# Fused pre-norm attention and mixture-of-experts block: the seventh shared half moved from ahead of the expert items into their first turn

## The chip, the cores and the metric

One Trainium2 chip, one core. The metric is the device time of one launch in microseconds (us); lower is better. The kernel before was timed in three runs.

## What is computed

Sixteen sequences of 256 tokens, 128 channels, float32. First a linear attention with 16 heads behind a layer norm, then a feed-forward block behind a second layer norm. The block's second half is what matters here, cut to its core:

```python
x = x + attention(layernorm(x))            # elu + 1 features, wo, bias
z = layernorm(x)                           # 4096 tokens x 128
logits = z @ router_w.T                    # 16 experts
top_vals, top_idx = top_k(logits, 2); gates = sigmoid(top_vals)
moe    = sum over the 2 chosen experts of gate * ((silu(z @ G_e) * (z @ U_e)) @ D_e)
shared = (silu(z @ SG.T) * (z @ SU.T)) @ SD.T        # hidden size 256, every token
out = x + moe + shared
```

## The kernel before, in words

**Stages.** The 4096 tokens are worked in eight quads of 512 for attention, second norm, router and ranks. GpSimd (POOL) scatters each token's normed row, twice, to the memory of its expert (`routed`, L383). Then tables are made of which 128 rows form an item and of which expert it is. There are at most 79 items; the program runs TURNS = 5 turns of BODY = 16 items, 80 in all. Turn 0 is written out as `body(0, True)`; turns 1 to 4 are a loop over `body(it, False)`. At the end the result rows, scattered to memory by POOL (`results`, L400), are read back by SyncE (SP) and summed by VectorE (DVE) in `total` and `total_half`, and written out.

**An item** goes through all engines as a pipeline. SP loads its 128 rows (`XS`, L354, L359 and L343). TensorE (PE) transposes them (L1180) and, for the item three before, the hidden values (L1183); ScalarE (ACT) copies both from PSUM (L498); PE multiplies by gate and up weights (L1189); ACT takes the silu (L502), DVE the product (L830); PE multiplies by the down weights (L1197); DVE adds it into `Y` (L838) and the row number (L843, which raises `s_acc`). POOL waits on `s_acc` ahead of its scatters.

**The shared expert** is worked in HALVES = 16 halves of 256 tokens. A half is: gate and up matmuls (PE), silu (ACT), product (DVE), down matmuls (PE), addition into `X1` (DVE). They are spread over three places. AHEAD = 7 of them run ahead of the items, while the last scatters run (`shared_gu` L1005, `shared` L508, `shared_h` L849, `shared_d` L1015, `shared_add` L854). PIECES = 4 are cut into steps within turns 1 to 4: gate matmuls after items 1 and 2 of the turn (L1204), silu at 3 (L529), up matmuls at 5 and 6 (L1204), product at 8 (L934), down matmuls at 10 and 11 (L1209), addition at 13 (L940). The last five follow the items.

**Order and waits.** Every engine runs its own program in the order written; semaphores hold it. Two rotating buffers for silu and product (`sh_s`, `sh_h`) and PSUM banks picked by `i % 3` (`banks_of`) set how far the halves ahead overlap. The last three halves ahead have their down result in banks of their own (`down_bank`), and DVE adds them together at the end of the stage.

**What starts the items.** SP loads the rows of items 0 and 1 once quads 0 to 6 have been scattered (L348 and L349), or, where they need it, once quad 7 has been too (L353). It then reads 14 entries of the table into registers (the read is recorded at L302), waits until the padding (L356) and all scatters (L357) have landed, and issues 14 loads (L359). PE reads 20 entries of the table at the start of each turn (L302 too), DVE 16. At item 2 PE waits for that item's load (L1177), and everything later in PE's program is behind that wait. Item 4 of turn 0 also waits until all the additions of the halves ahead are done (L1224), as down results of items share their banks.

Of the kernel before, what the change touches and what calls it, by code (L numbers as in the profile page):

```python
# [31 lines left out]
TURNS = -(-MAX_ITEMS // BODY)  # L32
ITEMS = TURNS * BODY
HALF = 2 * P
HALVES = TOKENS // HALF
AHEAD = 7
PIECES = TURNS - 1
WIDE = HALF
AFTER = AHEAD + PIECES * WIDE // HALF
LATE = AHEAD + PIECES - AFTER  # L40
WLEAD, YLEAD = 4, 5
# [2 lines left out]
FIRST = 2  # L44
DONE_FIRST = 16
DUE = {3: (0,), 2: (1,), 1: (2, 3)}
PARTS = 3
PAD_ROWS = 8
YROW = D + 2
# [25 lines left out]
def preln_block(nc, x, w_att, bo, w_ffn, consts, tokid, out):  # L75
# [17 lines left out]
    with ExitStack() as ctx:  # L93
        def sb(name, shape, dt=F32):
            return ctx.enter_context(nc.sbuf_tensor(name, shape, dt))
# [4 lines left out]
        def sem(name):  # L100
            return ctx.enter_context(nc.semaphore(name))
# [7 lines left out]
        X1 = sb("X1", [P, NQ * QTOK])  # L109
        ZT = sb("ZT", [P, NQ * QTOK])  # L110
# [3 lines left out]
        TOK = sb("TOK", [P, NQ * QUAD * TOP_K], U32)  # L114
        bo_row = sb("bo_row", [PARTS, D])
        bo_rest = sb("bo_rest", [PARTS, 2, D])
        bo_part = sb("bo_part", [PARTS, PARTS, D], BF16)
        bo_sum = sb("bo_sum", [PARTS, 2, D], BF16)
        bo_parts = sb("bo_parts", [PARTS, D], BF16)
        ones = sb("ones", [P, P], BF16)  # L120
# [97 lines left out]
        def banks_of(i):  # L218

            return early[i % 3] if i < AHEAD else late[(i - AFTER) % 2]  # L220

        def down_bank(i):

            if AHEAD - 3 <= i < AHEAD:
                return early[i % 3][0 if i % 3 == 0 else 1][:, 0:2 * D]
            return banks_of(i)[0][:, 0:2 * D] if i == HALVES - 1 else pSD

        def count_of(i):

            return i if i < AHEAD else i + LATE  # L230

        def place(i):

            return i % 2 if i < AHEAD else (i - AFTER + 1) % 2

# [37 lines left out]
        h_gu, h_silu, h_h, h_d, h_add = sem("h_gu"), sem("h_silu"), sem("h_h"), sem("h_d"), sem("h_add")  # L273
        h_up = sem("h_up")
# [25 lines left out]
        def values(eng, row, most):  # L300

            return nc.values_load_multi_w_load_instructions(  # L302
                row, engines=(eng.engine,), min_val=0, max_val=most,
                skip_runtime_bounds_check_because="the table is clamped where it is made")[1]
# [5 lines left out]
        def _(sp):  # L310
            for q in range(NQ):
                sp.dma_start(quad(X, q).rearrange("p (b f) -> p b f", b=SPQ), x_v[q]).then_inc(s_x[q], 16)
                if q == 2:
                    sp.dma_start(bo_row[:, :], bo.to_broadcast([PARTS, D])).then_inc(s_bo, 16)
            sp.dma_start(WF[:, :], w_ffn).then_inc(s_wf, 16)
# [90 lines left out]
        def _(act):  # L406
# [88 lines left out]
            def item_t(n, j, rows=True, hid=True):  # L495
                a, b = (0 if rows else 1), (2 if hid else 1)
                act.wait_ge(s_T, n + 1)
                nc.scalar.copy(xhT[:, j % 2, a:b, :], pXH[j % 2][:, a:b, :]).then_inc(s_xhT, 1)  # L498

            def silu(n, j):  # L500
                act.wait_ge(s_gu, n + 1)
                nc.scalar.activation(sg[:, j % 2, :], pGU[j % 2][:, 0:EXP_DIM], ACT.Silu).then_inc(s_silu, 1)  # L502
# [16 lines left out]
            def body(it, first):  # L519
                for j in range(BODY):  # L520
                    n = it * BODY + j
                    item_t(n, j, hid=not (first and j < 3))
                    if not (first and j < 1):
                        silu(n - 1, (j - 1) % BODY)
                    if not first and j == 3:

                        act.wait_ge(h_gu, it + AHEAD)
                        act.wait_ge(h_h, it + (AHEAD - 1))
                        nc.scalar.activation(sh_s[0][:, 0:2 * WIDE], piece[:, 0:2 * WIDE], ACT.Silu).then_inc(h_silu, 1)  # L529

            body(0, True)
# [22 lines left out]
        def _(dve):  # L554
# [273 lines left out]
            def hidden(n, j):  # L828
                dve.wait_ge(s_silu, n + 1)
                nc.vector.tensor_tensor(h[:, j % 2, :], pGU[j % 2][:, EXP_DIM:2 * EXP_DIM], sg[:, j % 2, :],  # L830
                                        ALU.mult).then_inc(s_h, 1)

            def gather(n, j, y):

                dve.wait_ge(s_D, n + 1)
                wait(dve, s_y, n)
                part = Y[:, bass.ds(y, D)]
                nc.vector.scalar_tensor_tensor(part, pY[j % 2], XS[:, j, D + 1:D + 2], part, ALU.mult, ALU.add).then_inc(s_y, 1)  # L838

            def gather_row(n, j, y):  # L840
                wait(dve, s_acc, n)
                index = Y[:, D:].bitcast(U32)[:, bass.ds(y, 1)]
                nc.vector.tensor_tensor(index, XS[:, j, D:D + 1], index, ALU.add).then_inc(s_acc, 1)  # L843
# [75 lines left out]
            def body(it, first):  # L919
                y = values(dve, table[0:1, T_Y, bass.ds(it * BODY, BODY)], BLOCKS * YROW)  # L920
                for j in range(BODY):
                    n = it * BODY + j
                    if not (first and j < YLEAD):
                        gather(n - YLEAD, (j - YLEAD) % BODY, y[j])
                    if not (first and j < 2):
                        hidden(n - 2, (j - 2) % BODY)
                    if not (first and j < YLEAD):
                        gather_row(n - YLEAD, (j - YLEAD) % BODY, y[j])
                    if not first and j == 8:

                        dve.wait_ge(h_up, it)
                        dve.wait_ge(h_silu, it + AHEAD)
                        dve.wait_ge(h_d, it + (AHEAD - 1))
                        nc.vector.tensor_tensor(sh_h[0][:, 0:2 * WIDE], piece[:, 0:2 * WIDE], sh_s[0][:, 0:2 * WIDE],  # L934
                                                ALU.mult).then_inc(h_h, 1)
                    if not first and j == 13:

                        dve.wait_ge(h_d, it + AHEAD)
                        x1 = X1[:, bass.ds(it * WIDE + (AHEAD * HALF - WIDE), WIDE)]
                        nc.vector.tensor_tensor(x1, pSD[:, 0:WIDE], x1, ALU.add).then_inc(h_add, 1)  # L940

            body(0, True)
# [28 lines left out]
            for i in range(AFTER, HALVES):  # L971
                shared_h(i)
                if i > AFTER:
                    shared_add(i - 1)
                for q in DUE.get(HALVES - i, ()):
                    total(q)
# [8 lines left out]
        def _(pe):  # L985
# [214 lines left out]
            def experts(it, count):  # L1200
                return values(pe, table[0:1, T_EXP, bass.ds(it * BODY, count)], (EXPERTS - 1) * F_EXP)

            def piece_gu(it, f, w0):
                return nc.tensor.matmul(piece[:, f * WIDE:(f + 1) * WIDE], WF[:, w0 + f * P:w0 + (f + 1) * P],  # L1204
                                        ZT[:, bass.ds(it * WIDE + (AHEAD * HALF - WIDE), WIDE)], start=True, stop=True)

            def piece_d(t):
                for f in range(2):
# [4 lines left out]
            def body(it, first):  # L1213

                w = experts(it, BODY + WLEAD)
                for j in range(BODY):
                    n = it * BODY + j


                    transposes(n, it, j, hid=not (first and j < 3))  # L1220
                    if not (first and j < 1):
                        gate_up(n - 1, (j - 1) % BODY, w[j + 3])
                    if first and j == 4:
                        pe.wait_ge(h_add, AHEAD)  # L1224
                    if not (first and j < 4):
                        down(n - 4, (j - 4) % BODY, w[j])
                    if not first and j == 1:
                        pe.wait_ge(h_h, it + (AHEAD - 1))
                        piece_gu(it, 0, F_SG)
                    if not first and j == 2:  # L1230
                        piece_gu(it, 1, F_SG).then_inc(h_gu, 1)
                    if not first and j == 5:
                        pe.wait_ge(h_silu, it + AHEAD)
                        piece_gu(it, 0, F_SU)
                    if not first and j == 6:
                        piece_gu(it, 1, F_SU).then_inc(h_up, 1)
                    if not first and j == 10:
                        pe.wait_ge(h_h, it + AHEAD)
                        pe.wait_ge(h_add, it + (AHEAD - 1))
                        for t in range(WIDE // P - 1):  # L1240
                            piece_d(t)
                    if not first and j == 11:
                        piece_d(WIDE // P - 1).then_inc(h_d, 1)


# [5 lines left out]
            for t in range(QUAD):  # L1251
                i = nc.tensor.matmul(pZ[0:1, 256:256 + EXPERTS], ones[:, 0:1], chosen_all[:, t, :],
                                     start=(t == 0), stop=(t == QUAD - 1))
            for t in range(QUAD):
                i = nc.tensor.matmul(pZ[0:1, 272:272 + EXPERTS], ones[:, 0:1], chosen[:, t, :],
                                     start=(t == 0), stop=(t == QUAD - 1))
# [4 lines left out]
                             start=True, stop=True).then_inc(t_end, 1)  # L1261
# [4 lines left out]
                             start=True, stop=False)  # L1266
            nc.tensor.matmul(pZ[:, 0:EXPERTS], top_b[:, :], CN[0:EXPERTS, C_ONE:C_ONE + EXPERTS], start=False, stop=True)
            nc.tensor.matmul(pZ[:, 2 * EXPERTS:3 * EXPERTS], cnt_e[:, :], CN[0:EXPERTS, C_ONE:C_ONE + EXPERTS],
                             start=True, stop=True).then_inc(t_cum, 1)
# [84 lines left out]
```

## Time and profile before

| what | us |
|---|---|
| median of 3 runs (lowest, highest) | 240.56 (239.77, 241.37) |
| profiled execution, its own time | 241.09 |
| its span, first to last instruction | 239.2 |
| PE busy, of the span | 211.9 |
| DVE busy | 162.1 |
| ACT busy | 128.2 |
| POOL busy | 123.3 |

The rows come from one profiled execution. Its own time is 1.9 us above its span, which is what lies ahead of the first and behind the last instruction. Busy shares are averages over stages with different limits, so they bound nothing by themselves. PE is matmul work, PEld weight loads beside it. A name with a q behind it (SPq, POOLq) is the engine's sequencer: register reads, waits and the issue of transfers. Buffer names are those of the memory, which several stages share: `attT` is the items' `xhT`, `att` their `sg` and `h`, `rq` and `eq` are `sh_s[0]` and `sh_h[0]`, `rk` and `ek` are `sh_s[1]` and `sh_h[1]`.

### The profile page before, as it was taken

The numbers are of one execution on the slowest core, as the hardware profiler recorded it, in microseconds if no ns is written. First come the engines' busy times: TensorE is split into PE (matmuls) and PEld (weight loads), VectorE is DVE, ScalarE is ACT, GpSimd is POOL, SyncE is SP. The second block draws the span as 40 slices with busy tenths as digits, with TensorE's granted clock in tenths as the row PEclk, the third lists the DMA queues.
The fourth block names the chain that finished last, engine by engine and source line by source line (L and its number), as shares of the span: only waits on it lengthen the run. The fifth ranks groups of instructions, "written<-read, shape, count | busy, mean of one in ns | idle before, by whom it ended". The sixth has DMA issues, their size and how long they took to land.

```text
span 239.2 us, 5386 instructions
## 1 busy us (share of the span) xinstructions
PE 211.9 (89%) x1334; PEld 172.5 (72%) x1335; DVE 162.1 (68%) x759; ACT 128.2 (54%) x341; POOL 123.3 (52%) x132
## 2 busy tenths in 40 slices
PE   5989999999999989899969899899979979989920
PEld 2566777777777776468949788888968969968910
DVE  4696899989889858377316556556646645662796
ACT  2678898798695442511127665555646546542200
POOL 0000005777777777777604766757657656774000
PEclk9999999999999999999979999999999999999985
DMA  7999996211111111149334534433433433111998
GB/s 226 412 403 146 222 360 206 66 55 45 60 56 45 60 58 56 45 133 150 85 80 112 149 91 113 113 98 97 113 89 99 116 84 88 55 47 50 363 388 295
DMA packets 26842, 33.06 MB, mean 138 GB/s; under 512 B 4531, under 2 KB 21046, under 8 KB 26694
## 3 DMA queue, kind: packets, MB, share of 16 engines
q1 hardware_dynamic: 18934, 21.16, 31.2%
q0 software_dynamic: 4096, 8.46, 11.1%
q10 hardware_dynamic: 3792, 3.21, 4.9%
q8 instruction: 8, 0.13, 0.2%
q14 instruction: 12, 0.10, 0.1%
HBM read 15.74 MB, written 12.75 MB: 119 GB/s over the span
## 4 chain that ended last, share of the span: by engine, by line
PE 45%; issue 13%; DVE 12%; POOL 10%; DMA 8%; ACT 8%; SPq 2%; POOLq 1%; DVEq 0%; ACTq 0%
POOL routed L383 10%; PE pZ L1189 8%; PE pQ L1189 7%; PE pKVN L1045 4%; PE pN L1197 4%; PE pKVN L1197 4%; DMA routed<-ZB,ROWS 3%; PE pKVN L1204 3%; PE pT L1180 2%; PE pT L1183 2%; PE pN L1096 2%; PE pN L1183 2%; PE pN L1180 2%; PE pKV L1035 2%; DVE X L958 2%
## 5 line engine op out<-in xcount | busy, mean ns | idle before, releaser
L383 POOL DMA_INDIRECT routed<-ZB,ROWS x64 | 61.7, 964 | 56.8 <-DVE ROWS L711 37.9
L400 POOL DMA_INDIRECT results<-Y x64 | 61.4, 959 | 38.2 <-DVE Y L843 23.1
L838 DVE SCALAR_TENSOR_TENSOR Y<-pN,XS,Y 128x128 f32 x40 | 14.0, 351 | 19.8 <-PE pN L1197 13.3
L498 ACT COPY attT<-pT 128x256 f32<-128x256 f32 (+1 forms) x42 | 15.2, 363 | 21.9 <-PE pT L1183 17.0
L1189 PE MATMUL pZ<-WF,attT 128*128 x80 | 25.6, 402 | 0.0
L1189 PE MATMUL pQ<-WF,attT 128*128 x80 | 25.2, 398 | 0.3 <-ACT attT L498 0.3
L838 DVE SCALAR_TENSOR_TENSOR Y<-pKVN,XS,Y 128x128 f32 x40 | 14.0, 350 | 17.0 <-PE pKVN L1197 16.8
L498 ACT COPY attT<-pN 128x256 f32<-128x256 f32 (+1 forms) x41 | 15.1, 367 | 11.8 <-PE pN L1183 11.3
L1180 PE MATMUL pT<-CN,XS 128*128 128x128 f32 x40 | 11.5, 287 | 6.5 <-issue 5.5
L1197 PEld LDWEIGHTS pN<-WF,attT 128*128 128x128 f32 x80 | 15.0, 190 | 2.4 <-issue 0.4
L1197 PEld LDWEIGHTS pKVN<-WF,attT 128*128 128x128 f32 x80 | 15.1, 190 | 2.1
L1197 PE MATMUL pN<-WF,attT 128*128 x80 | 15.6, 276 | 0.2 <-ACT attT L498 0.2
L1045 PE MATMUL pKVN<-WA,XNT 128*128 128x256 f32 x64 | 15.6, 387 | 0.0
L1197 PE MATMUL pKVN<-WF,attT 128*128 x80 | 15.5, 275 | 0.0
L426 ACT ACTIVATE XN<-X,a_rs 128x128 f32<-128x128 f32 x32 | 13.2, 483 | 2.6 <-DVE a_rs L594 2.6
L989 PE MATMUL pZ<-ones 128*128 128x512 bf16 x39 | 11.2, 435 | 2.8 <-DVE V L560 2.8
L502 ACT ACTIVATE att<-pQ 128x128 f32<-128x128 f32 x40 | 11.1, 278 | 4.5 <-PE pQ L1189 2.7
L502 ACT ACTIVATE att<-pZ 128x128 f32<-128x128 f32 x40 | 11.2, 280 | 4.2 <-PE pZ L1189 2.2
L830 DVE TENSOR_TENSOR att<-pQ,att 128x128 f32<-128x128 f32 x40 | 11.2, 281 | 2.9 <-ACT att L502 2.9
L1189 PEld LDWEIGHTS pQ<-WF,attT 128*128 128x128 f32 x80 | 12.3, 194 | 1.1 <-issue 0.6
L1045 PEld LDWEIGHTS pKVN<-WA,XNT 128*128 128x128 f32 x64 | 11.6, 190 | 1.9 <-ACT XNT L441 0.5
L1189 PEld LDWEIGHTS pZ<-WF,attT 128*128 128x128 f32 x80 | 12.4, 196 | 0.5
(192 smaller groups left out, 514.2 us busy)
## 6 DMA issues: line engine op xcount, KB each, us to landing
XS<-routed SPq DMA_DIRECT2D x80, 65.0 KB, 1.9
Y<-pad SPq DMA_DIRECT2D x1, 4160.0 KB, 25.2
WF<-w_ffn SPq DMA_DIRECT2D x1, 3456.0 KB, 14.5
ZB<-results SPq DMA_DIRECT2D x6, 512.0 KB, 5.9
X<-x SPq DMA_DIRECT2D x8, 256.0 KB, 5.2
routed<-pad SPq DMA_DIRECT2D x25, 65.0 KB, 13.0
out<-X ACTq DMA_DIRECT2D x6, 256.0 KB, 5.1
routed<-ZB,ROWS POOLq DMA_INDIRECT x64, 2.3
```

What stands on the lines that cost most here:

```text
L383: nc.gpsimd.indirect_dma_start(routed, bass.IndirectOffsetOnAxis(ap=ROWS[:, q, t, k:k + 1], axis=0), Z[:, q, t, k, :], None).then_inc(scat ...
L400: nc.gpsimd.indirect_dma_start(results, bass.IndirectOffsetOnAxis(ap=Y[:, b * YROW + D:b * YROW + D + 1].bitcast(U32), axis=0), Y[:, b * Y ...
L426: i = nc.scalar.activation(XN[:, q % 2, t, :], X[:, bass.ds(q * QTOK + t * D, D)], ACT.Identity, bias=a_rs[:, 5, bass.ds(q * QUAD + t, 1)] ...
L498: nc.scalar.copy(xhT[:, j % 2, a:b, :], pXH[j % 2][:, a:b, :]).then_inc(s_xhT, 1)
L502: nc.scalar.activation(sg[:, j % 2, :], pGU[j % 2][:, 0:EXP_DIM], ACT.Silu).then_inc(s_silu, 1)
L830: nc.vector.tensor_tensor(h[:, j % 2, :], pGU[j % 2][:, EXP_DIM:2 * EXP_DIM], sg[:, j % 2, :], ALU.mult).then_inc(s_h, 1)
L838: nc.vector.scalar_tensor_tensor(part, pY[j % 2], XS[:, j, D + 1:D + 2], part, ALU.mult, ALU.add).then_inc(s_y, 1)
L989: nc.tensor.matmul(bank[:, :], ones[:, :], ones[:, :].unsqueeze(1).to_broadcast([P, QUAD, P]), start=True, stop=True)
L1045: i = nc.tensor.matmul(pKVN[:, t, :], XNT[:, q % 2, t * P:(t + 1) * P], WA[:, W_KV:W_KV + 2 * D], start=True, stop=True)
L1180: i = nc.tensor.transpose(pXH[j % 2][:, 0, :], XS[:, j, 0:D], ident)
L1189: nc.tensor.matmul(pGU[j % 2][:, 0:2 * EXP_DIM], xhT[:, j % 2, 0, :], WF[:, bass.ds(w, 2 * EXP_DIM)], start=True, stop=True).then_inc(s_gu, 1)
L1197: nc.tensor.matmul(pY[j % 2], xhT[:, (j + 3) % 2, 1, :], WF[:, 2 * EXP_DIM:][:, bass.ds(w, D)], start=True, stop=True).then_inc(s_D, 1)
```

## The change

AHEAD goes from 7 to 6 and PIECES from 4 to 5, so that the seventh half becomes a piece like those of turns 1 to 4, within turn 0. AFTER stays 11, so the five halves behind the items stay as they are. The steps of a piece get their places from a table: the second number of each pair holds in turn 0, the first in turns 1 to 4, where the places are the old ones. All the counts that the semaphores wait for move with it.

```diff
-AHEAD = 7
-PIECES = TURNS - 1
+AHEAD = 6
+PIECES = TURNS
+SLOTS = {"gate": (1, 5), "silu": (3, 7), "up": (5, 9), "product": (8, 11), "down": (10, 13), "add": (13, 15)}
...
# ScalarE, body(it, first)
-                    if not first and j == 3:
-                        act.wait_ge(h_gu, it + AHEAD)
-                        act.wait_ge(h_h, it + (AHEAD - 1))
+                    if j == SLOTS["silu"][first]:
+                        act.wait_ge(h_gu, it + (AHEAD + 1))
+                        act.wait_ge(h_h, it + AHEAD)
                         nc.scalar.activation(sh_s[0][:, 0:2 * WIDE], piece[:, 0:2 * WIDE], ACT.Silu).then_inc(h_silu, 1)
...
# VectorE, body(it, first)
-                    if not first and j == 8:
-                        dve.wait_ge(h_up, it)
-                        dve.wait_ge(h_silu, it + AHEAD)
-                        dve.wait_ge(h_d, it + (AHEAD - 1))
+                    if j == SLOTS["product"][first]:
+                        dve.wait_ge(h_up, it + 1)
+                        dve.wait_ge(h_silu, it + (AHEAD + 1))
+                        dve.wait_ge(h_d, it + AHEAD)
                         nc.vector.tensor_tensor(sh_h[0][:, 0:2 * WIDE], piece[:, 0:2 * WIDE], sh_s[0][:, 0:2 * WIDE],
                                                 ALU.mult).then_inc(h_h, 1)
-                    if not first and j == 13:
-                        dve.wait_ge(h_d, it + AHEAD)
-                        x1 = X1[:, bass.ds(it * WIDE + (AHEAD * HALF - WIDE), WIDE)]
+                    if j == SLOTS["add"][first]:
+                        dve.wait_ge(h_d, it + (AHEAD + 1))
+                        x1 = X1[:, bass.ds(it * WIDE + AHEAD * HALF, WIDE)]
                         nc.vector.tensor_tensor(x1, pSD[:, 0:WIDE], x1, ALU.add).then_inc(h_add, 1)
...
# TensorE, body(it, first)
-                    if not first and j == 1:
-                        pe.wait_ge(h_h, it + (AHEAD - 1))
+                    at = {step: SLOTS[step][first] for step in SLOTS}
+                    if j == at["gate"]:
+                        pe.wait_ge(h_h, it + AHEAD)
                         piece_gu(it, 0, F_SG)
-                    if not first and j == 2:
+                    if j == at["gate"] + 1:
                         piece_gu(it, 1, F_SG).then_inc(h_gu, 1)
-                    if not first and j == 5:
-                        pe.wait_ge(h_silu, it + AHEAD)
+                    if j == at["up"]:
+                        pe.wait_ge(h_silu, it + (AHEAD + 1))
                         piece_gu(it, 0, F_SU)
-                    if not first and j == 6:
+                    if j == at["up"] + 1:
                         piece_gu(it, 1, F_SU).then_inc(h_up, 1)
-                    if not first and j == 10:
-                        pe.wait_ge(h_h, it + AHEAD)
-                        pe.wait_ge(h_add, it + (AHEAD - 1))
+                    if j == at["down"]:
+                        pe.wait_ge(h_h, it + (AHEAD + 1))
+                        pe.wait_ge(h_add, it + AHEAD)
                         for t in range(WIDE // P - 1):
                             piece_d(t)
-                    if not first and j == 11:
+                    if j == at["down"] + 1:
                         piece_d(WIDE // P - 1).then_inc(h_d, 1)
```

## Rows read from the trace of the kernel before

**Rows 1.** The page, busy tenths in 40 slices of the span: TensorE and its granted clock.
```profile
PE   5989999999999989899969899899979979989920
PEclk9999999999999999999979999999999999999985
```

**Rows 2.** Windows: length, busy us of PE, PEld, DVE, ACT, POOL, granted clock, DMA.
```profile
119.82:122.93 3.11, 1.11 (x4) 0.50 (x5) 0.72 (x2) 0.71 (x3) 0.00 (x0) 0.94 0.20 43
122.93:126.53 3.60, 3.60 (x13) 2.97 (x14) 0.58 (x2) 1.59 (x6) 0.00 (x0) 0.58 0.60 125
...
137.35:156.10 18.75, 17.51 (x113) 15.70 (x113) 10.66 (x50) 10.69 (x33) 12.94 (x14) 1.00 0.41 109
...
174.85:193.75 18.90, 17.53 (x113) 15.72 (x113) 10.68 (x50) 10.69 (x33) 12.19 (x13) 1.00 0.38 101
```

**Rows 3.** Chain of waits into the items (start us, us, what).
```profile
107.86 7.75 DMA routed<-ZB,ROWS
...
117.28 3.07 SPq L302
...
121.02 1.87 DMA XS<-routed
...
122.93 0.48 PE pT L1180
```

**Rows 4.** Timeline, end of the stage ahead and first items: start us, us, what, idle before.
```profile
115.03 0.60 PE L1005 MATMUL pKVN<-ZT,WF 128*128 128x256 f32 x2
...
116.31 0.91 SPq L354 DMA_DIRECT2D XS<-routed  x2
...
116.75 1.05 PE L1015 MATMUL pKVN<-WF,eq 128*128 128x128 f32 x8
...
117.97 0.96 POOL L383 DMA_INDIRECT routed<-ZB,ROWS  x1 [0.31 <-issue]
...
118.66 1.16 PE L1015 MATMUL pKVN<-WF,eq 128*128 128x128 f32 x8
...
120.42 0.30 PE L1180 MATMUL pT<-CN,XS 128*128 128x128 f32 x1 [0.60 <-issue]
```

**Rows 5.** Timeline of TensorE, first transposes of items 6 and 15 of turn 0 and of turn 1's first two.
```profile
127.40 0.27 PE L1180 MATMUL pT<-CN,XS 128*128 128x128 f32 x1
...
135.28 0.27 PE L1180 MATMUL pN<-CN,XS 128*128 128x128 f32 x1
...
137.35 0.33 PE L1180 MATMUL pT<-CN,XS 128*128 128x128 f32 x1 [1.03 <-issue]
...
138.34 0.27 PE L1180 MATMUL pN<-CN,XS 128*128 128x128 f32 x1
```

**Rows 6.** Chain of waits within turn 1, with its piece (start us, us, what).
```profile
139.37 0.43 PE pKVN L1204 x2
...
143.08 0.58 PE pQ L1189 x2
...
149.46 0.45 PE pKV L1209 x4
...
153.19 0.57 PE pZ L1189 x2
...
154.86 1.24 issue
```

**Rows 7.** Timeline of VectorE, a piece's product and addition in turn 1.
```profile
147.17 0.68 DVE L934 TENSOR_TENSOR eq<-pKVN,rq 128x512 f32<-128x512 f32 x1
...
152.78 0.42 DVE L940 TENSOR_TENSOR X<-pKV,X 128x256 f32 x1
```

**Rows 8.** Timeline of POOL, its last waits for the items and its last scatter.
```profile
200.85 0.96 POOL L400 DMA_INDIRECT results<-Y  x1 [0.79 <-DVE Y L843]
...
217.60 0.96 POOL L400 DMA_INDIRECT results<-Y  x1 [0.30 <-issue]
```

**Rows 9.** Chain of waits behind the items (start us, us, what).
```profile
219.93 3.69 DMA ZB<-results
```

More of the change, by code:

```diff
@@ L1204, in piece_gu @@
                 return nc.tensor.matmul(piece[:, f * WIDE:(f + 1) * WIDE], WF[:, w0 + f * P:w0 + (f + 1) * P],
-                                        ZT[:, bass.ds(it * WIDE + (AHEAD * HALF - WIDE), WIDE)], start=True, stop=True)
+                                        ZT[:, bass.ds(it * WIDE + AHEAD * HALF, WIDE)], start=True, stop=True)
             def piece_d(t):
```

## The prediction

> **What bounds the kernel now.** I read the busy tenths of the page first, then windows by stage, then the chain of waits, then the timeline at the two places that the change touches. The tenths show TensorE at 9 in nearly every slice from the middle on, at full granted clock but for one slice in the middle and the end [rows 1]. The windows say the same for the turns: of the 18.75 us of turn 1 it is busy 17.51 (94%), while DVE and ACT are each busy 10.7 and POOL 12.9 [rows 2]. So within the turns the length of PE's own program is the time. What PE isn't busy there is mostly the gap between two turns, 1.24 us in which it reads its table entries [rows 6].
>
> Ahead of the items it is another matter. PE is done with the seven halves at 118.66 + 1.16 = 119.82, has its table entries at 120.42, transposes items 0 and 1 and then stands until 122.93, when the rows of item 2 have landed [rows 4, 3]. Between 119.82 and 122.93 it is busy 1.11 of 3.11 us [rows 2]. The chain into 122.93 holds no TensorE: a late scatter landing at 115.61, SP's read of 14 table entries (3.07 us from 117.28), the load issued at 121.02, its landing after 1.87 us [rows 3]. Beside it runs POOL, whose last scatter is issued at 117.97 to 118.93 [rows 4]; it must land too before SP may go on. The items start when SP and POOL allow it, and PE has slack there.
>
> **Part 1, the seventh half leaves the stage ahead.** PE loses its eight gate and up matmuls (115.03 to 116.75, 1.72 us) and eight down matmuls (1.12), together 2.84 [rows 4]. ACT loses one silu and DVE one product and one addition. What is late next? The down matmuls of half 3 end near 115.03, where the first matmul of the seventh half stands now; DVE's product of half 5 needs that, as the two product buffers alternate. So the product ends near 115.9, half 4's down matmuls fill 115.1 to 116.2, half 5's end at about 117.3. PE is free 119.82 - 117.3 = 2.5 us earlier. Its table read, now 118.66 to 120.42 at the longest, starts 2.5 us earlier as well and is over by about 118. Items 0 and 1 were issued at 116.31 to 117.22 [rows 4]; with 1.9 us to land, taken from item 2's [rows 3], they can be transposed at 118.3 and 119. Then PE is at item 2's wait, which ends at 122.93 as before. SP's waits on scatters, padding and table name nothing that was moved, its queue holds the same loads, and POOL's queue has no instruction of the half. The 2.5 us gained go into that wait: I take 0. It can't be below nothing, as no instruction is added there; the upper end is 2.5, if the loads come that much sooner for some reason.
>
> **Part 2, the piece enters turn 0.** Turns 1 to 4 hold such a piece, so its price is a difference of two turns. Without a piece: nine items of turn 0 take 135.28 - 127.40 = 7.88, so 0.876 each; item 15 with the turn's gap takes 137.35 - 135.28 = 2.07; the first item of a turn takes 138.34 - 137.35 = 0.99 [rows 5]. A plain turn at full clock is 0.99 + 14 x 0.876 + 2.07 = 15.32. Turn 1, with its piece, is 18.75 [rows 2]. The piece costs 18.75 - 15.32 = 3.43 us.
>
> Where it comes from: two gate steps and two up steps at 0.43 and two down steps at 0.45 on PE make 2.62 [rows 6]. The other 0.81 is PE waiting for neighbours that the piece occupies: item matmuls of 0.58 where 0.43 is usual, behind the silu and behind DVE's work (0.15 and 0.14), and a gap between turns of 1.24 against 1.03 [rows 5, 6]; the rest lies around the product of 0.68 [rows 7]. PE in turn 0 has no free stretch to hide the six steps in: items follow each other at 0.876, which is the spacing of its own matmuls. Loads don't hold it back either: SP issues its 14 loads in 7.84 us, 0.56 each, against 0.876 per item.
>
> The places differ from those of turns 1 to 4. The product follows the up steps by one item, not two. But DVE's place 11 waits for the same down matmul that PE issues just ahead of the last up step, then has three short instructions of the items ahead of the product; the up step of 0.43 is over by then: 0. The down steps at 13 come two items (1.75) after the product's place, as in the other turns: 0. The addition at 15 (0.42 [rows 7]) sits right ahead of DVE's table read. In the other turns it costs 0.14 at an item; here it may cost up to 0.42 in the gap, or nothing, since DVE's first result of the new turn is not wanted at once. I keep 3.43, with 2.62 (six steps and no waiting) and 3.43 + 0.42 = 3.85 as ends. The new waits in turn 0 (PE on product 6 at place 5, on the silu at 9, on the product at 13; ACT on the gate steps at 7; DVE at 11 and 15) have the rest of the items behind them in each queue, as in turns 1 to 4, which is how the 0.81 arises. The wait for all additions ahead (item 4) is met by about 118: 0.
>
> **Part 3, what is behind turn 0.** Does a delay of 3.4 us reach the end? Turns 1 to 4 keep their programs (turn 3 took 18.90 [rows 2]). POOL last stands for the items at 200.85 and issues its last scatter at 217.60 [rows 8]; its idle of 0.79 there is a wait for DVE, so POOL is held by the items and moves with them. SP reads the results back at 219.93 [rows 9], behind POOL. The five halves behind the items stay. All of it moves by the full delay.
>
> **Part 4, the clock.** PE's granted clock was 0.58 over 122.93 to 126.53, mostly the 1.2 GHz level, after a stretch in which it was busy a third of the time [rows 2]. Items 2 to 4 took 3.60 us there, against 3 x 0.876 = 2.63: 0.97 lost. That stretch is in the time of before too. After the change PE is nearly idle for some 5.6 us (117.3 to 122.93) instead of 3.1. I take 0 for it, as the row nearest to it is the same stretch; below, -0.97 if the clock came back at once; above, another such stretch.
>
> A rule bears on this. The Trainium skill (TensorE: Matmul & The Clock Gate, "HAM oscillation — how this bites in real kernels") says that matmul work waiting for a transfer can lose the full clock and then starts slow each time. The dip right behind item 2's wait agrees. By the rule the longer idle stretch speaks against this change; by the rows alone the dip stays as long as it is.
>
> **Sum.** Against the profiled execution: 241.09 + 0 (start) + 3.43 (piece) + 0 (clock) = 244.52, a span of 239.2 + 3.4 = 242.6. The median of the three runs lies 0.53 below that execution, so I forecast 240.56 + 3.43 = **244.0 us**. Two executions can tell about 1% (2.4 us here) from no change.
>
> **The rivals.**
>
> - *The low clock lasts longer.* With PE idle longer ahead of item 2, the full clock comes back one such stretch later: another 0.97. For it: the clock fell exactly there after a short idle stretch. Against: it fell only once, and in the dip PE was already busy throughout. Time 244.0 + 1.0 = 245.0. Chance 0.18.
> - *The piece costs only its own matmuls.* Its places in turn 0 leave the neighbours free, or the dip gets shorter by the same amount: 240.56 + 2.62 = 243.2, at worst for this forecast near 242.8. For it: the steps are set elsewhere than in turn 1. Against: the same silu and product stand in the same queues. Chance 0.12.
> - *The items start when PE is ready (the other side).* Place: item 2's wait. If the loads of items 2 and later land by 120.4 and not at 122.89, then the 2.5 us ahead are gained: 240.56 + 3.43 - 2.5 = 241.5, and with the dip gone as well 240.5: not slower. It decides only from the point at which the landing is no later than PE's arrival. Against it: POOL's last scatter ends its issue at 118.93 whatever PE does, and behind it come a landing, SP's issue and 1.9 us of load [rows 3, 4]. Chance 0.06.
> - *The piece is hidden and the start is gained too.* PE's 94% in the turns leave no room: 240.56 - 2.5 = 238.1. Chance 0.02.
>
> **How the numbers follow.** The forecast has 0.62, its own ends 243.2 to 244.4. With the longer dip and the cheap piece 0.92 is held between about 242.8 and 245.4; the executions of before lie up to 0.8 from their median, so I leave a little at each end: 242.7 to 245.4. Slower by over 1% (above 242.97): the forecast, the long dip, and most of the cheap piece, 0.62 + 0.18 + 0.06 = 0.86. Within 1%: the rest of the cheap piece and the start gained, 0.12. Faster by over 1%: 0.02.
>
> **What would show it.** Item 2's first transpose still at about 122.9, released by its load, with the SP and POOL rows ahead of it unchanged; PE's last down matmul ahead at about 117.3 and a longer wait behind items 0 and 1. In turn 0 two L1204 pairs, two up pairs, two groups of L1209, and turn 1's first transpose at about 140.8, not 137.35. Turns 1 to 4 at 18.7 to 18.9 each, the tail shifted and not reshaped. The forecast is wrong if item 2 starts clearly ahead of 122.9, if turn 1 starts before 140, or if POOL's last scatters come less late than turn 1 does.

## The result, and the profile after

| | median, us | runs | against before, same chips (95% interval) |
|---|---|---|---|
| before | 241.24 | 10 | |
| changed | 245.03 | 10 | 1.0146 (1.0108 to 1.0184) |

The change costs 1.46%, which is 3.5 us of 241.24; the medians are 3.79 apart, which the interval holds too. The forecast was 3.43 more, or 244.0, with a range of 242.7 to 245.4; of the 1.0 us by which 245.03 lies above it, 0.7 is the kernel before itself, at 241.24 in ten runs and 240.56 in the first three. The total and its direction came as forecast, two of its terms did not. Executions in a slower state, at a lower clock and over 1.5% above the fastest of their kernel, are left out of all medians, ratios and intervals here. The profiled execution of the changed kernel has a span of 243.3 us, 4.1 above that of before. Its line numbers are one higher (L1181 is L1180 of before).

The page, TensorE's busy tenths and granted clock in 40 slices:

```profile
PE   5999999999999899899559999979979979989920
PEclk9999999999999999999959999999999999999995
```

Counted from 0, slices 19 and 20 (115.6 to 127.7 us) are busy 5 and 5, where [rows 1] have 9 and 6, and the clock digit of slice 20 has fallen from 7 to 5: TensorE waits longer there, and its clock is at the lower level all through slice 20. The windows of the same stages, columns as in [rows 2]:

```profile
118.00:124.84 6.84, 1.66 (x4) 0.75 (x5) 0.66 (x2) 0.81 (x3) 1.33 (x2) 0.71 0.24 58
124.84:128.52 3.68, 3.68 (x15) 3.06 (x16) 0.58 (x2) 1.75 (x6) 0.00 (x0) 0.61 0.61 127
128.52:141.38 12.86, 12.38 (x82) 11.14 (x81) 7.81 (x35) 7.53 (x24) 7.03 (x8) 1.00 0.43 112
141.38:160.16 18.78, 17.51 (x112) 15.72 (x113) 10.72 (x50) 10.69 (x33) 12.65 (x14) 1.00 0.40 106
...
178.90:197.70 18.80, 17.49 (x112) 15.69 (x112) 10.70 (x50) 10.69 (x33) 12.21 (x13) 1.00 0.38 101
```

The loop turns are unchanged: turn 1 took 18.78 where it took 18.75, turn 3 18.8 where it took 18.90. Of the 4.1 us 4.03 lie ahead of turn 1: it starts at 141.38 and not at 137.35. They fall into two parts. Item 2 starts at 124.84, not 122.93, and from there to turn 1 it is 16.54, not 14.42 [rows 3, 5].

The chain of waits into item 2 (start us, us, what):

```profile
108.57 8.91 DMA routed<-ZB,ROWS
...
119.26 2.98 SPq L303
...
122.91 1.89 DMA XS<-routed
...
124.84 0.47 PE pT L1181
```

It is the chain of [rows 3] link by link, without TensorE. The scatter starts 0.71 later and takes 1.16 longer to land; the links behind take as long as before. The 0.71 comes from the opening of the kernel, ahead of every changed instruction: the first group of 24 matmuls of ones took 8.04 here and 7.19 there, and POOL's scatters are 0.7 late long before the shared halves. The timeline around the wait shows what the forecast said of this stage:

```profile
116.75 1.16 PE L1016 MATMUL pN<-WF,ek 128*128 128x128 f32 x8
...
118.29 0.91 SPq L355 DMA_DIRECT2D XS<-routed  x2
118.68 0.95 POOL L384 DMA_INDIRECT routed<-ZB,ROWS  x1 [0.30 <-DMA routed<-ZB,ROWS]
120.27 0.33 PE L1181 MATMUL pT<-CN,XS 128*128 128x128 f32 x1 [2.36 <-DMA XS<-routed]
...
124.84 0.47 PE L1181 MATMUL pT<-CN,XS 128*128 128x128 f32 x1 [2.59 <-DMA XS<-routed]
```

TensorE is done with six halves at 117.91, 1.9 us earlier than with seven (119.82), or 2.6 without the 0.71 of the opening. It stands 2.36 us ahead of item 0 and 2.59 ahead of item 2, and its clock falls within that wait:

```profile
120.95:124.84 3.89, 1.30 (x3) 0.58 (x4) 0.29 (x1) 0.55 (x2) 0.00 (x0) 0.50 0.15 34
```

From 120.9 to 127.7 it is at the lower level, 6.8 us. In the trace of before that was 3.4 us, from 122.6 to 126.0. As item 2 came late here, 3.9 of the 6.8 us passed in the wait and cost next to nothing.

In turn 0, the chain with its piece:

```profile
133.10 0.58 PE pQ L1190 x2
...
138.26 0.45 PE pKV L1210 x4
...
139.58 0.45 PE pKV L1210 x4
...
140.90 0.48 issue
141.38 0.32 PE pT L1181
```

One matmul is late (0.58, behind the silu) and the gap between the turns is 0.48, where it was 1.03 without a piece [rows 5] and 1.24 with an early one [rows 6]. Behind the product (0.68 at 135.88) nothing on TensorE is late. So the piece did not cost its 3.43 of the loop turns. POOL's last wait and last scatter moved with the rest, 200.85 to 204.80 and 217.60 to 221.57 [rows 8]:

```profile
204.80 0.96 POOL L401 DMA_INDIRECT results<-Y  x1 [0.76 <-DVE Y L844]
...
221.57 0.96 POOL L401 DMA_INDIRECT results<-Y  x1 [0.31 <-issue]
```

### The profile page after: what moved, and what is told of

Same layout as the page of the kernel before. It is cut to its first block, busy times and chain, and to the rows that moved or that the text cites. A ratio compares the mean times of both kernels' runs of the same rounds, so it can differ in the third digit from the quotient of the medians.

```text
span 243.3 us, 5390 instructions
## 1 busy us (share of the span) xinstructions
PE 213.3 (88%) x1334; PEld 172.6 (71%) x1335; DVE 162.1 (67%) x759; ACT 128.0 (53%) x341; POOL 123.3 (51%) x132
## 4 chain that ended last, share of the span: by engine, by line
PE 50%; issue 12%; POOL 10%; DVE 10%; ACT 7%; DMA 7%; SPq 2%; POOLq 1%; DVEq 0%; ACTq 0%
POOL routed L384 9%; PE pZ L1190 8%; PE pQ L1190 7%; PE pKVN L1046 5%; PE pZ L990 4%; DMA routed<-ZB,ROWS 4%; PE pKVN L1205 4%; PE pN L1198 4%; PE pKVN L1198 3%; PE pT L1181 2%; PE pT L1184 2%; PE pN L1097 2%; PE pN L1184 2%; PE pKV L1210 2%; PE pN L1181 2%
## 5 line engine op out<-in xcount | busy, mean ns | idle before, releaser
L1190 PE MATMUL pQ<-WF,attT 128*128 x80 | 25.7, 404 | 0.0
L1181 PE MATMUL pT<-CN,XS 128*128 128x128 f32 x40 | 11.5, 288 | 9.3 <-DMA XS<-routed 5.0
L990 PE MATMUL pZ<-ones 128*128 128x512 bf16 x39 | 12.1, 461 | 2.8 <-DVE V L561 2.8
L1181 PEld LDWEIGHTS pT<-CN,XS 128*128 128x128 f32 x40 | 5.8, 145 | 11.3 <-DMA XS<-routed 5.9
L831 DVE TENSOR_TENSOR att<-pZ,att 128x128 f32<-128x128 f32 x40 | 11.2, 280 | 3.6 <-ACT att L503 3.6
```

The lines of the kernel that those rows point to most:

```text
L990: nc.tensor.matmul(bank[:, :], ones[:, :], ones[:, :].unsqueeze(1).to_broadcast([P, QUAD, P]), start=True, stop=True)
L1181: i = nc.tensor.transpose(pXH[j % 2][:, 0, :], XS[:, j, 0:D], ident)
L1190: nc.tensor.matmul(pGU[j % 2][:, 0:2 * EXP_DIM], xhT[:, j % 2, 0, :], WF[:, bass.ds(w, 2 * EXP_DIM)], start=True, stop=True).then_inc(s_gu, 1)
```

## The experiments

Twelve kernels ran, in three groups of four, each group on one chip and each kernel timed beside the kernel before. The medians of before were 240.3, 242.6 and 241.2 us in the three groups, so ratios are compared, and medians only within a group. Theory A: the piece is the whole loss. Rival B: six halves ahead start the items later. Rival C: they start them earlier. Three more came up on the way. Theory D: a piece at late places in its turn costs less. Theory E: TensorE stands longer with six halves ahead, so that its clock stays low for longer. Theory F: SP's read of its table entries, behind a late scatter, makes the times scatter.

**Six halves ahead, the seventh left out** (group 1). The seventh half's share is missing from the output. Edit on the kernel before, with the counts and offsets of the later pieces kept in place:

```diff
-AHEAD = 7
+AHEAD = 6
-AFTER = AHEAD + PIECES * WIDE // HALF
+AFTER = 7 + PIECES
```

> Six halves ahead, the seventh left out altogether (neither ahead nor in turn 0; its shared part is missing from the output). What is left of the change is the shorter stage ahead. Theory A (the start is set by SP and POOL and the change does nothing to it; what the changed kernel lost is its piece): within 0.4 us of the kernel before, and turn 0 from item 2 to turn 1 again 14.4 us. Rival B (six halves ahead start the items later on average, as item 2 at 124.8 and not 122.9 in the one trace after): 1 to 2 us slower than before. Rival C (the start gained): up to 2.5 us faster.

Measured 242.41 us, 1.0084 (1.0044 to 1.0124): with less work it is 2.0 us slower. Theory A can't explain that, and rival C had it faster. Rival B named the size but not the mechanism: item 2 started at 123.30, near the 122.93 of before. The windows behind it show another cause:

```profile
117.50:123.30 5.80, 1.12 (x5) 0.53 (x5) 0.71 (x2) 0.81 (x3) 1.36 (x2) 0.92 0.28 71
123.30:126.30 3.00, 3.00 (x10) 2.43 (x11) 0.34 (x2) 1.19 (x4) 0.00 (x0) 0.50 0.55 130
126.30:129.30 3.00, 3.00 (x13) 2.64 (x12) 0.86 (x4) 1.30 (x4) 0.11 (x1) 0.51 0.55 132
129.30:132.30 3.00, 3.00 (x23) 2.79 (x22) 2.01 (x10) 2.00 (x7) 1.94 (x3) 1.00 0.29 76
```

The granted clock is 0.50 and 0.51, the 1.2 GHz level, for 6 us behind item 2; in the trace of before it was back after 3.1. TensorE is busy in all of it and gets 10 and 13 matmuls done in windows of the same length in which it later does 23. With the part ahead of item 2, from 122.4 on, the low stretch is 6.8 us long. From item 2 to turn 1 it took 15.85, against 14.42.

**The extra piece** (group 1). All seven halves ahead and turn 0's piece besides, added into a buffer that nobody reads. Edit on the changed kernel, offsets and counts adapted:

```diff
-AHEAD = 6
+AHEAD = 7
-AFTER = AHEAD + PIECES * WIDE // HALF
+AFTER = 11
-    nc.vector.tensor_tensor(x1, pSD[:, 0:WIDE], x1, ALU.add)
+    nc.vector.tensor_tensor(spare[:, :] if first else x1, pSD[:, 0:WIDE], x1, ALU.add)
```

> The kernel before with all seven halves ahead, and a piece in turn 0 as in the changed kernel besides (it works the seventh half again and adds it into a spare buffer, so the piece is work on top). Theory A (the piece is the whole loss, priced as the trace after shows it, about 2.1 in turn 0): 2.0 to 2.6 us slower than before. If the price is that of turns 1 to 4 (3.4): 3.2 to 3.8 slower. Rival B (the start is part of the loss): this kernel is 1 to 2 us faster than the changed one.

Measured 244.77 us, 1.0174 (1.0129 to 1.022), 4.2 us slower, more than theory A at either price, and no faster than the changed kernel, against rival B. Turn 0 from item 2 on took 16.63, so the piece added 2.21, close to the 2.12 of the trace after. The low clock past item 2 lasted 3.1, as before. But turn 1 took 19.36 and the later ones 0.14 to 0.18 more than before, and that is not the piece's own cost. In turn 1 DVE's product came 0.27 later behind nothing that the profile names:

```profile
149.75 0.69 DVE L936 TENSOR_TENSOR eq<-pKVN,rq 128x512 f32<-128x512 f32 x1 [0.27 <-issue]
```

**The piece twice** (group 3). The same without the spare buffer: the sum goes into X1, where the seventh half's share is then twice.

```diff
-    nc.vector.tensor_tensor(spare[:, :] if first else x1, pSD[:, 0:WIDE], x1, ALU.add)
+    nc.vector.tensor_tensor(x1, pSD[:, 0:WIDE], x1, ALU.add)
```

> Seven halves ahead and a piece in turn 0 besides, as in the kernel with the extra piece, but added into X1 and not into a spare buffer (the seventh half's shared part is then in the output twice), so that no buffer is added. Its clock dip should be that of the kernel before. Theory E: turn 0 longer by 2.1, the loop turns as before (18.8), 2.1 to 2.7 us slower than before, about 1.2 less than the changed kernel. Rival (the piece alone is the whole loss, as the 4.2 us of the kernel with the spare buffer would have it): 3.6 to 4.2 us slower.

Measured 244.97 us, 1.0171 (1.0129 to 1.0213): the same again. The expectation missed, and the added buffer is not the reason. The trace had turns 1 and 2 at 19.37 and 18.93, as long as in the other kernel with eight counts ahead of the loop. In the changed kernel, with the same code for the piece, the loop turns are 18.7 to 18.9. So both kernels overstate the piece by a cost in their loop turns, about 1 us, whose cause stays open; by turn 0 alone the piece is 2.2.

**Late places in all turns**, on the kernel before and on the changed kernel (group 1). This is the edit on the changed kernel; on the kernel before the same places are written as numbers:

```diff
-SLOTS = {"gate": (1, 5), "silu": (3, 7), "up": (5, 9), "product": (8, 11), "down": (10, 13), "add": (13, 15)}
+SLOTS = {"gate": (5, 5), "silu": (7, 7), "up": (9, 9), "product": (11, 11), "down": (13, 13), "add": (15, 15)}
```

> The kernel before, with the steps of its four pieces at the late places that turn 0 has in the changed kernel (gate 5 and 6, silu 7, up 9 and 10, product 11, down 13 and 14, addition 15). Theory D (late down steps let TensorE read its table entries behind queued matmuls: the gap between turns was 0.48 behind turn 0 of the changed kernel and 1.24 behind the others, and the product stood nowhere in the way): each of the four turns 1.2 to 1.4 us shorter, 5 us faster in all. Rival: the places don't matter and turn 0 is cheap only as the first turn: the same as before within 0.4 us.

> The changed kernel with the late places in all five turns. Theory D: 4 to 5 us faster than the changed kernel, so 0.5 to 1.5 us faster than the kernel before. Rival: as the changed kernel, 3.4 to 3.8 us slower than before. If the start is no loss, it lies above the late-placed version of the kernel before by turn 0's piece, 2 us.

Measured 239.05 us for the first, 0.9949 (0.9926 to 0.9972), and 242.44 for the second, 1.0092 (1.0057 to 1.0127). The direction of theory D holds, its size is far off: 1.2 to 1.3 us in four turns, not 5. The two late-placed kernels are 3.4 us apart, nearly as far as the early-placed ones and not the 2 that were expected of the piece alone. The turns of the first took 18.13, 18.28 and 18.55 (18.75, 18.75, 18.90 before). Its chain at the end of turn 1 and at the place of the silu (start us, us, what):

```profile
147.78 0.58 PE pQ L1189 x2
...
152.29 0.53 PE pQ L1189 x2
155.69 0.81 issue
```

The gap is down from 1.24 to 0.81, not to 0.48. The 0.53 at 152.29, and two more like it early in the turn, have no counterpart in turn 0 of the changed kernel. Late places are worth 0.35 to 0.6 us in each of turns 1 to 3. The two kernels also show the clock again: from item 2 to turn 1 the second took 18.11, with the low clock for 6 us of it, where the changed kernel took 16.54 with 2.9.

**TensorE held busy while it waits** (group 2), on the changed kernel, the kernel before and the one without the seventh half (whose share is missing from the output). `hold` issues matmuls of ones into a free bank; on the kernel before the numbers are 3 and 4, with a wait for four additions:

```diff
+            pe.wait_ge(h_add, 3)
+            hold(pAT, 5)
             pe.wait_ge(t_table, 2)
             body(0, True)
...
+                    if first and j == 1:
+                        hold(pAT, 13)
```

> The changed kernel, with matmuls of ones (no result used) on TensorE where it waits: 5 ahead of item 0 and 13 behind item 1, ahead of item 2's wait. Theory E (the clock: with six halves ahead TensorE stands long enough that its clock stays at the low level for 3 to 6 us past item 2): the dip goes or is short, 1.0 to 2.0 us faster than the changed kernel, so 1.6 to 2.6 slower than the kernel before. Rival (the later start is SP's or the DMA's): as the changed kernel, 3.6 slower, within 0.4.

> The kernel before with 3 such matmuls ahead of item 0 and 4 behind item 1. Theory E: its dip (3.1 us past item 2, 0.97 lost) goes or shortens: 0.5 to 1.0 us faster than before. Against the changed kernel held in the same way it is faster by the piece alone, 2.1 us. Rival: the same as before within 0.3.

> Six halves ahead, the seventh left out altogether (its shared part is missing from the output), TensorE held busy as in the held changed kernel. Theory E: the 1.9 us that leaving the half out cost go; within 0.4 us of the held kernel before, 0.5 to 1.0 us faster than the kernel before. Rival (items start later with six ahead for another reason): still 1 to 2 us slower than before.

Measured: changed and held 244.47 us, 1.0083 (1.0045 to 1.0121); before and held 242.00, 0.9976 (0.9934 to 1.0019); seventh left out and held 241.73, 0.9969 (0.9933 to 1.0006). The last is the clear one. Unheld it was 0.84% slower than before, held 0.31% faster, and the intervals don't meet; held, it is level with the held kernel before (241.73 and 242.00). For the changed kernel the gain is less sure: held it lost 0.83%, unheld 1.46% in the first measurement and 1.25% in group 3, and these intervals overlap. The trace of the kernel without the seventh half, at the wait:

```profile
120.54 0.33 PE L1180 MATMUL pN<-CN,XS 128*128 128x128 f32 x1 [1.09 <-DMA XS<-routed]
...
121.16 2.97 PE L989 MATMUL pKV<-ones 128*128 128x512 bf16 x13
123.97 0.27 PE L1180 MATMUL pT<-CN,XS 128*128 128x128 f32 x1
```

and its windows:

```profile
118.50:123.97 5.47, 3.91 (x19) 1.94 (x18) 0.29 (x1) 0.81 (x3) 0.80 (x1) 1.00 0.27 72
123.97:127.00 3.03, 3.03 (x20) 2.55 (x19) 1.06 (x5) 2.16 (x7) 0.00 (x0) 1.00 0.61 131
```

The clock stays at 1.00 and item 2 to turn 1 takes 13.15. The held changed kernel took 15.38: 15.38 - 13.15 = 2.23 is the piece at full clock. Their medians are 2.74 apart; 0.28 of the rest is turn 1, which took 19.07 in the held changed kernel and 18.79 in the other, from a cause that stays open. The held kernel before is the same as before within its interval, so the 0.5 to 1.0 us expected there aren't shown. Item 2 was late in its trace (124.74), the seven matmuls ran out at 122.6, and the low clock came after all for about 3.4 us, from 0.6 behind item 2's start. Seven may be too few for a late landing; no run with more on this kernel tests that.

**SP reads its table entries early** (group 3), on the kernel before and on the changed kernel:

```diff
+            sp.wait_ge(t_table, 2)
+            at = values(sp, table[0:1, T_ROW, 0:BODY], EXPERTS * REGION)
             sp.wait_ge(scat[0], 16 * QUAD * TOP_K * NQ // 2)
             sp.wait_ge(scat[1], 16 * QUAD * TOP_K * (NQ // 2 - 1))
-            sp.wait_ge(t_table, 2)
-            at = values(sp, table[0:1, T_ROW, 0:FIRST], EXPERTS * REGION)
...
-            at += values(sp, table[0:1, T_ROW, FIRST:BODY], EXPERTS * REGION)
```

> The kernel before with one edit: SP reads its 16 table entries before it waits for the scatters of quads 0 to 6, not 2 before and 14 after the first loads. Theory F (part of the scatter between executions is that read, 3 us behind a landing that comes anywhere from 115.6 to 117.5): the times spread less, the median 0 to 1.5 us below before's on the same chip, item 2 at 122.7 to 123.4. Rival: the read is never late, the same as before.

> The changed kernel with the same edit. With SP's read out of the way in both, the distance to e10 is the change alone: theory E with the piece at 2.1 to 2.7 and the longer low clock at 1.0 to 1.9 gives 3.3 to 4.3 us slower than the kernel before with the early read. Rival (the late start belonged to the change): 1.5 to 2.5.

Measured 241.39 us, 0.9996 (0.9962 to 1.0031), and 244.17, 1.0108 (1.0062 to 1.0154). Theory F falls on this chip: neither median nor spread changed (239.22 to 242.52, against 239.53 to 242.53). The two kernels are 2.8 us apart, in neither expectation's span; item 2 started at 122.87 and 122.93.

**The changed kernel once more** (group 3).

> The changed kernel itself once more, on the same chip as the two others: 3.4 to 4.0 us slower than before. Its trace is a second look at the start: item 2 at 122.8 to 124.9, then the low clock for 3 to 6 us, against 3.1 and 3.4 in the traces with seven halves ahead.

Measured 243.94 us, 1.0125 (1.0082 to 1.0168), 2.8 us by the medians, less than expected though within the first measurement's interval. Item 2 started at 122.78, where the first trace had 124.84, and the low clock lasted 3.0 from there, 3.4 in all:

```profile
122.78:125.78 3.00, 3.00 (x10) 2.43 (x11) 0.34 (x2) 1.19 (x4) 0.00 (x0) 0.51 0.60 131
125.78:128.78 3.00, 3.00 (x21) 2.72 (x20) 1.48 (x7) 1.95 (x6) 0.71 (x1) 1.00 0.55 135
```

This clears the start of the items. Item 2's transpose over all traces with seven halves ahead: 122.87, 122.91, 122.93, 123.01, 123.30, 123.74, 124.74. With six: 122.78, 122.85, 122.93, 123.30, 123.63, 123.97, 124.84. (At 123.63 and 123.97, and at 123.30 with seven, it was the held matmuls that ended last.)

Every execution lists the mean granted clock of its span, and in group 3 this sorts the times. Of before's 17 executions four had 0.986 or more and took 239.53 to 239.82; twelve had 0.975 to 0.979 and took 240.94 to 242.53. The changed kernel's six had 0.979 and 0.980 (243.65, 243.40), 0.974 twice, and 0.968 and 0.969 (244.73, 244.23). None was above 0.980. At 0.978 to 0.980 the two kernels are about 2.2 apart, which is the piece; the other 0.6 of the 2.8 goes with the classes, as the changed kernel is never in the best class and is often in one that before did not show there.

**All that helped together** (group 2): seven halves ahead, late places, 3 and 4 held matmuls, SP's early read.

> Seven halves ahead, the pieces at the late places, TensorE held busy as in the held kernel before, and SP reads all 16 of its table entries before it waits for the scatters (3 us of reading off its path when a scatter of quad 6 lands late). Theories D and E: the late places give 1.4 as measured, the clock 0.5 to 1.0, the reading 0 to 0.5: 2.0 to 2.9 us faster than before. Rival: as the late-placed kernel alone, 1.4 faster.

Measured 238.45 us, 0.983 (0.9783 to 0.9876), faster than both kernels. Its six executions lie within 0.63 us, where before's on that chip span 3.6. In its trace the clock stays at 1.00 through item 2:

```profile
117.50:123.30 5.80, 5.45 (x34) 3.60 (x33) 2.07 (x5) 1.26 (x4) 1.57 (x2) 1.00 0.27 66
```

More was gained (4.1 us) than the 2.0 to 2.9 expected. This chip is the one where late landings were seen in three traces (item 2's chain began with a scatter that landed at 116.4 to 116.9), so the early read may have counted here as it did not in group 3. That was not tried alone on this chip.

## Why the prediction was right in its total and wrong in its terms

**What sets the start: right.** SP, POOL and the load release item 2 in every trace without held matmuls, with six halves or seven. The seventh half's time ahead is given away in that wait. TensorE was free 1.9 us earlier in the first trace, 2.6 without that trace's slow opening, and 2.8 in the second; the forecast was 2.5. The 1.9 us by which item 2 came late in the first trace are 0.71 from the opening and 1.16 from a landing, and the second trace has neither.

The time from item 2's first transpose to turn 1's, beside the low clock of each trace (us; in brackets the part of it behind the start of item 2):

| kernel, trace | item 2 | turn 1 | between | low clock |
|---|---|---|---|---|
| before | 122.93 | 137.35 | 14.42 | 3.4 (3.1) |
| extra piece | 122.91 | 139.54 | 16.63 | 3.4 (3.1) |
| changed, first | 124.84 | 141.38 | 16.54 | 6.8 (2.9) |
| changed, second | 122.78 | 139.36 | 16.58 | 3.4 (3.0) |
| changed, SP's early read | 122.93 | 140.56 | 17.63 | 6.8 (4.9) |
| changed, late places | 122.85 | 140.96 | 18.11 | 6.8 (6.1) |
| seventh left out | 123.30 | 139.15 | 15.85 | 6.8 (5.9) |
| seventh left out, held | 123.97 | 137.12 | 13.15 | none |
| changed, held | 123.63 | 139.01 | 15.38 | none |

Turn 1's first transpose in six of them, in the order of the table (extra piece, changed for the second time, changed with late places, the seventh left out, the same held, changed and held):

```profile
139.54 0.33 PE L1182 MATMUL pT<-CN,XS 128*128 128x128 f32 x1 [0.48 <-issue]
...
139.36 0.33 PE L1181 MATMUL pT<-CN,XS 128*128 128x128 f32 x1 [0.48 <-issue]
...
140.96 0.32 PE L1181 MATMUL pT<-CN,XS 128*128 128x128 f32 x1 [0.48 <-issue]
...
139.15 0.32 PE L1180 MATMUL pT<-CN,XS 128*128 128x128 f32 x1 [1.04 <-issue]
...
137.12 0.32 PE L1180 MATMUL pT<-CN,XS 128*128 128x128 f32 x1 [1.09 <-issue]
...
139.01 0.32 PE L1181 MATMUL pT<-CN,XS 128*128 128x128 f32 x1 [0.48 <-issue]
```

**The piece at 3.43: the term that was too large.** It measured 2.2 by four pairs of this table: 16.63 - 14.42 = 2.21, 16.58 - 14.42 = 2.16, 15.38 - 13.15 = 2.23 and 18.11 - 15.85 = 2.26. That is below the stated floor of 2.62, since the floor left out a gain. The six matmul steps cost their 2.62, the silu 0.15; but product and addition held nothing up, and the gap behind turn 0 shrank from 1.03 to 0.48. With late down steps queued, TensorE's read of its table entries (1.41 us in the trace of before, 1.38 after) begins 1.1 us ahead of the last matmul's end, where it began 0.5 ahead. The prediction had the gap grow, by the 0.21 within its 3.43 and by up to 0.42 more for the addition; it shrank by 0.55. The step that failed is the subtraction of a turn put together from turn 0 (15.32) from loop turn 1 (18.75), which puts all that differs between the two on the piece. Late places took 0.35 to 0.6 us off a loop turn. By the same subtraction a late piece in a loop turn is still 18.13 - 15.32 = 2.81, or 0.6 above the 2.2 of turn 0. The three matmuls of 0.53 and the gap of 0.81 would make up that 0.6; why the loop turns have them stays open.

**The clock at 0: the term that was too small.** This was the first rival, at a chance of 0.18. Shorter work ahead means more standing ahead of item 2, and TensorE's clock is then at the 1.2 GHz level for 6.8 us in four of five unheld traces, against 3.4 in the other one and in four of the five with seven halves. The longer stretch costs 15.85 - 14.42 = 1.4 us without a piece and 18.11 - 16.58 = 1.5 with one, about half of the 3 us by which it is longer behind item 2. The rival was given 0.97. That price came from items 2 to 4 (3.60) less three full items (2.63), but TensorE's first down matmuls come at the end of item 4 (126.47), so the three are shorter than full items. The stretch of before itself cost 14.42 - 13.15 = 1.3. Left out of the sum by the choice of "the nearest row", the clock was the reason why six halves without the seventh are 2.0 us slower than seven. The Trainium skill (TensorE: Matmul & The Clock Gate, "HAM oscillation — how this bites in real kernels") has a long wait for a transfer followed by slow matmuls. The runs agree: behind waits of 2.6 to 3.8 us ahead of item 2 the clock was 0.50 to 0.52 for the first 3 us from item 2 on in all five, and where TensorE was held busy through the wait it stayed at 1.00.

**The sum.** 2.2 for the piece and 0.6 to 2.0 for the clock (the first from group 3, the second from the kernel without the seventh half) make 2.8 to 4.2. Measured were 3.5 (2.6 to 4.4 by the interval) and 2.8 once more. That 3.43 + 0 came out near is luck: two errors of opposite sign. What the prediction said of the loop turns and of the tail held: 18.7 to 18.9 each, POOL's last scatter 3.97 us later for a turn 1 that is 4.03 later. Of its own signs of being wrong one was met: turn 1 was not to start before 140, and in the second trace it started at 139.36, with the piece at 2.2 and a low clock no longer than before.

## What to carry to other kernels

Here, work ahead of a wait that another engine sets cost nothing and on TensorE was worth more than nothing: it kept the clock up for what followed. Before moving such work behind the wait, look at how long TensorE would stand, and count one more low-clock stretch as a term of the sum. Filling the wait with matmuls that nobody reads took the loss away where the stand was long; on the kernel before it gained nothing that the runs can tell from noise. Price a step from a turn of the same kind, with the same places: the same steps cost 3.4 early in a loop turn, 2.8 to 3.2 late in it and 2.2 late in turn 0.

## What the runs showed of the hardware

The length of the low clock around the same wait was not fixed: 6.8 us in four of the five unheld traces with six halves ahead and 3.4 in the fifth; 3.4 in four of the five with seven and none in one, though TensorE was fully busy in all of them from item 2 on. In the trace with none (the piece twice) TensorE stood 0.94 us ahead of item 2, nearly as long as the 1.08 and 1.12 that went with 3.4 us in the traces of before and of the extra piece. What costs time is the part behind item 2. The changed kernel's second trace and the one with SP's early read have the same work in turn 0 and took 16.58 and 17.63 for it.

TensorE's and DVE's register reads of 20 and 16 table entries took 1.36 to 1.52 and 1.11 to 1.17 us at the four turns within the items, in both kernels; only how far ahead of the last matmul they begin could be moved.
